# Own buffers for the squares of the last two chunks of a gated recurrent block

### What is the reference?

```python
xn = _layernorm(x)                          # x: (1, 2048, 512)
# attention part: H = 16 heads of D = 128, K = 4 lags
q, k, v = (conv(silu(xn @ W)) for W in (Wq, Wk, Wv)); z = xn @ Wz
q, k = rope(q), rope(k); q, k = q / norm(q), k / norm(k)
for s in range(K):
    gate = sigmoid(lag(a, s) * b)
    out = out + (sum(q * lag(k, s)) * scale * gate)[..., None] * lag(v, s)
rms = rsqrt(mean(out * out, axis=-1) + 1e-6)   # the mean runs over all heads
s = (out * rms * norm_w * silu(z)) @ Wout
# feed-forward part, weights reduced to their signs
hidden = relu(xn @ sign(up).T * up_scale)
g = silu(hidden @ sign(down).T * down_scale * output_scale)
y = x + s * g
```

### What was edited?

The squares of chunks 62 and 63 are written to the two halves of `swapped_q`, and their DMAs read from there. The square of these two chunks has no wait on the DMA of the chunk before. Chunks 0 to 61 are as they were.

```diff
+    late_sq = [swapped["q"][:, i, :] for i in range(2)]
...
-        def add_squares(g, k):
+        def add_squares(g, k, squares=out_sq[:, :]):
             wait(pool, out_sq_done, k + 1)
             pool.sem_inc(sq_asked, 1)
-            nc.gpsimd.dma_start(sq_sum[:, cols(g)], out_sq[:, :], accum_op=ALU.add).then_inc(sq_added, 16)
+            nc.gpsimd.dma_start(sq_sum[:, cols(g)], squares, accum_op=ALU.add).then_inc(sq_added, 16)
...
-        for g in (1, 2, 3):
-            add_squares(g, NC - 4 + g)
+        add_squares(1, NC - 3)
+        add_squares(2, NC - 2, late_sq[0])
+        add_squares(3, NC - 1, late_sq[1])
...
-        def square_out(k):
+        def square_out(k, to=None):
             wait(act, o_done, k + 1)
-            wait(act, sq_added, 16 * k)
-            nc.scalar.activation(out_sq[:, :].rearrange("p (a n) -> p a n", a=2), out_sums, ACT.Square
+            if to is None:
+                wait(act, sq_added, 16 * k)
+                to = out_sq[:, :]
+            nc.scalar.activation(to.rearrange("p (a n) -> p a n", a=2), out_sums, ACT.Square
                                  ).then_inc(out_sq_done, 1)
...
-        square_out(NC - 2)
+        square_out(NC - 2, late_sq[0])
...
-        square_out(NC - 1)
+        square_out(NC - 1, late_sq[1])
```

### Where does the old version spend its time?

How to read it: one execution, slowest core, us unless ns; L and a number is a source line. 1 busy time by engine, 2 the same in 40 slices (tenths; PEclk the granted TensorE clock), 3 DMA queues, 4 the chain that set the end, 5 groups by cost and what they waited for, 6 DMA issues and landing times.

```text
span 1365.6 us, 23197 instructions
## 1 busy us (share of the span) xinstructions
PE 1342.8 (98%) x6824; PEld 1136.1 (83%) x6824; DVE 985.0 (72%) x1529; ACT 745.5 (55%) x2209; POOL 361.6 (26%) x508
## 2 busy tenths in 40 slices
PE   6999999999999999999999999998999999999998
PEld 5788888888888888888888888887888888888887
DVE  7898999989999899998999999995122223334432
ACT  5666666666666666566665666665543444432221
POOL 6134243343434333343333334333000000000001
PEclk9999999999999999999999999999999999999999
DMA  8233434334343433443433434335511101165544
GB/s 290 63 79 87 98 81 111 94 86 101 78 113 90 92 94 86 109 101 82 97 97 90 101 86 107 76 76 137 183 65 26 41 21 47 47 193 193 165 138 144
DMA packets 123419, 138.81 MB, mean 102 GB/s; under 512 B 30704, under 2 KB 67568, under 8 KB 123120
## 3 DMA queue, kind: packets, MB, share of 16 engines
q1 hardware_dynamic: 114160, 121.48, 31.1%
q0 software_dynamic: 9216, 16.78, 7.1%
HBM read 62.58 MB, written 25.30 MB: 64 GB/s over the span
## 4 chain that ended last, share of the span: by engine, by line
PE 96%; DMA 1%; DVE 1%; ACT 1%; POOL 1%; issue 0%; SPq 0%; POOLq 0%; DVEq 0%; ACTq 0%
PE bank L909 50%; PE bank L1411 12%; PE bank L1214 9%; PE bank L1201 8%; PE bank L962 4%; PE bank L984 4%; PE bank L973 4%; PE bank L950 2%; PE bank L899 1%; DMA sq_sum<-out_sq 1%; PE bank L886 0%; DMA up_raw<-in_x 0%; PE bank L925 0%; PE bank L117 0%; DVE y_k L753 0%
## 5 line engine op out<-in xcount | busy, mean ns | idle before, releaser
L645 ACT ACTIVATE bank<-bank 128x128 f32<-128x128 f32 x512 | 134.7, 263 | 92.1 <-PE bank L973 91.9
L753 DVE SCALAR_TENSOR_TENSOR y_q<-u_q,cw_q,y_q 128x512 f32<-128x512 f32 x192 | 144.2, 751 | 38.6 <-ACT y_q L610 31.1
L1190 DVE TENSOR_TENSOR hid_lo<-relu,hid_hi 128x512 fp32r<-128x512 f32 x64 | 44.3, 693 | 170.7 <-ACT hid_hi L1182 170.6
L753 DVE SCALAR_TENSOR_TENSOR y_k<-u_k,cw_k,y_k 128x512 f32<-128x512 f32 x192 | 145.2, 756 | 28.0 <-ACT y_k L610 21.1
L753 DVE SCALAR_TENSOR_TENSOR y_v<-u_v,cw_v,y_v 128x512 f32<-128x512 f32 x192 | 144.4, 752 | 6.9
L503 POOL TENSOR_TENSOR rq_win<-rq_win,const 128x32 f32<-128x32 f32 x64 | 27.5, 430 | 451.7 <-DMA rq_win<-rq_scratch 451.7
L487 POOL TENSOR_TENSOR rnorm<-norms,neg_half 128x8 f32<-128x8 f32 x64 | 111.9, 1749 | 9.9 <-POOL norms L483 8.9
L1178 ACT ACTIVATE relu<-bank,us_sb 128x512 f32<-128x512 f32 x64 | 44.1, 689 | 121.1 <-PE bank L1201 121.1
L1302 ACT ACTIVATE hid_hi<-o_raw 128x512 fp32r<-128x512 f32 x64 | 40.2, 630 | 115.9 <-PE bank L1411 97.0
L1362 DVE TENSOR_TENSOR hid_lo<-o_raw,hid_hi 128x512 fp32r<-128x512 f32 x64 | 43.8, 690 | 79.9 <-ACT hid_hi L1302 79.9
L1411 PE MATMUL bank<-x_hi,hid_hi 128*128 128x512 f32 x256 | 99.6, 389 | 0.0
(11 more groups left out here) (186 smaller groups left out, 3483.7 us busy)
## 6 DMA issues: line engine op xcount, KB each, us to landing
swapped_q<-y_q SPq DMA_DIRECT2D x128, 128.0 KB, 2.3
swapped_k<-y_k SPq DMA_DIRECT2D x128, 128.0 KB, 2.3
o_scratch<-o_buf SPq DMA_DIRECT2D x64, 256.0 KB, 2.5
sq_sum<-out_sq POOLq DMA_DIRECT2D x64, 256.0 KB, 3.4
o_raw<-o_scratch SPq DMA_DIRECT2D x64, 256.0 KB, 3.9
raw_q<-in_wq SPq DMA_DIRECT2D x16, 256.0 KB, 3.1
raw_k<-in_wk SPq DMA_DIRECT2D x16, 256.0 KB, 3.6
raw_v<-in_wv SPq DMA_DIRECT2D x16, 256.0 KB, 4.3
```

The lines of the kernel that those rows point to most:

```text
L645: last = nc.scalar.activation(block_of, block_of, ACT.Square, accum_out=norms[:, g1 % 2, i * BC + b:i * BC + b + 1])
L753: nc.vector.scalar_tensor_tensor(y[n][:, g % 2, :], u[n][:, g % 2, i:i + CH], cw[n][:, bass.ds(h * TAPS + i, 1)], y[n][:, g % 2, :], ALU.m ...
L1190: nc.vector.tensor_tensor(hid_lo[:, j % HS, :], relu[:, j % 2, :], hid_hi[:, j % HS, :].bitcast(fp32), ALU.subtract).then_inc(hid_lo_done, 1)
```

### How fast was the old version?

| quantity | value |
|---|---|
| median of 3 runs | 1365.18 us |
| lowest to highest | 1363.66 to 1366.58 us |
| the profiled execution, its own time | 1367.5 us |
| the profiled execution, its span | 1365.6 us |
| TensorE matmul busy | 1342.8 us, 98% |
| VectorE busy | 985.0 us, 72% |
| ScalarE busy | 745.5 us, 55% |
| GpSimd busy | 361.6 us, 26% |
| chain that ended last | PE 96%; DMA 1%; DVE 1%; ACT 1%; POOL 1% |
| `sq_sum<-out_sq` transfers | 64 of 256.0 KB, median 3.4 us to landing |

### Faster or slower?

About level: a run takes 0.35% less time than it did.

The kernel with the change took 1360.48 us (median of 7 runs, 1359.3 to 1360.83), the kernel before 1365.36 us (median of 7 runs, 1363.66 to 1366.58). The ratio is 0.9965, 95% interval 0.9956 to 0.9975: 4.9 us less. The profiled execution of after took 1360.12 us with a span of 1358.3 us, that of before 1367.5 us with a span of 1365.6 us.

A forecast was written before the change was run, and what follows sets the result against it. The prediction took TensorE to bound the kernel, except for its stall at the turn to feed-forward. 3.4 us of stall and 3.0 us of slow stretch gave 6.4 us: 1365.18 - 6.4 = 1358.8 us, range 1357.0 to 1361.8.

The forecast's parts named there:

- The bound: At the turn to feed-forward, TensorE stands still 3.81 us for chunk 62's square, which waits 3.44 us for chunk 61's DMA.
- Where the stall would end: Ahead of the last sum of values: square ends near 949.9, not 953.26; 3.4 us come off, 0.4 us stays.
- The second term: Behind the stall, sum of values and 24 down matmuls run 3.0 us slow, apparently at TensorE's lower clock; this goes.
- The next dependency: At up(0, 4): third weight group's signs ready near 953.5, needed at about 956.3; at the bound 4.8 us still left.
- The rival: Chunk 62's DMA overlaps weight loads, holds third weight group beyond 962 us, TensorE stalls longer: about 1368 us, chance 0.02.

### Why was the prediction right?

**The bound.** I said that TensorE, the limit of the whole kernel, was itself waiting at one place, between the last two chunks of attention and the feed-forward part, for the square of chunk 62, and that square for the transfer of chunk 61's squares out of the shared buffer. That wait is the main cause of the 4.9 us gained (1365.36 to 1360.48 us), and it is shown: with the full change and only this one wait put back the kernel took 1366.07 us, ratio 1.0 (0.9991 to 1.0009) to the kernel before; with only chunk 62's square in its own place it took 1361.02 us, ratio 0.9962 (0.9949 to 0.9975), the whole gain.

**Where the stall would end.** I put the square right behind the multiply into `o_buf` and left 0.4 us of stall ahead of the last sum of values. The trace after has the square 0.02 us behind the multiply and a stall of 0.40 us. This step was right.

**The second term.** I said that the matmuls behind the stall ran slow because the stall lowered TensorE's clock, and that this would go as well. The mechanism holds: the granted clock was 0.50 behind the stall before and is 1.00 throughout after. The kernel before with its stall filled by 16 spare matmuls, and the wait still in place, ran that stretch at a clock of 1.00 and was 2.1 us faster than the unchanged kernel beside it (1364.03 against 1366.16 us, ratio 0.9984, 0.9976 to 0.9993). One part of the term was read too high: I set the 2.10 us of the slow sum of values against 0.90, but behind the 0.40 us of stall that stay it takes 1.14.

**The step that missed: the size.** I forecast 6.4 us off, 3.4 for the stall and 3.0 for the slow stretch, hence 1358.8 us; 4.9 us came off, and 1360.48 was measured. By the medians both terms were too large. The lower clock is worth 2.1 us, and by estimate up to 2.6, as the filling ran up to 0.46 us longer than the stall would have. The stall is worth the rest: the kernel with only chunk 62's square moved is 3.0 us below the filled one (1361.02 against 1364.03), of which up to 0.46 us is that overrun, so 2.5 to 3.0 us. Together they are 5.1 us on that chip. The sum is the firmer reading, as 6.4 us lies outside the interval of the measured gain, 3.4 to 6.0 us. The split is less firm: by its interval the filled kernel gains 1.0 to 3.3 us, which does not exclude 3.0.

**Why the size was off.** The terms were read from one execution, and it was a dear one: it took 1367.5 us, above every one of the three timed runs of before that I had (1363.66 to 1366.58). Take the stretch from the first matmul of `up(0, 3)`, ahead of the stall, to the start of `up(0, 4)`, behind the slow matmuls. In that execution it took 15.24 us, after the change 9.07: 6.17 us, nearly the 6.4 I had summed. An execution of the kernel with the wait put back took 13.26 us there, so that the same wait cost only 4.19 us: the transfer was shorter, 6.48 us instead of 7.13, and so was the slow stretch. I took the sum of a dear execution off the median of the others, and the range was wide enough for that. The runs of the kernel before show a spread that goes with the clock: of 23 on one chip, the 7 with a mean granted clock of 0.997 have a median of 1367.1 us, the 8 with 0.999 one of 1365.4 us.

**The next dependency.** I named the signs of the third weight group as what might take some back, and at worst saw 4.8 us left. They were ready at 952.31, 3.1 us before TensorE came to them at 955.46 (I had put them near 953.5). Nothing was given back there. The rival, a load held up by the overlapping transfers until it made the kernel slower, did not come either: the signs waited for the multiply and not for the load. Chunk 61's transfer still took 6.8 us after the change, but nothing waits for it any more.

**What I had not asked: why the transfer was late.** The transfer that the square waited for took 7.1 us with 2 MB of weights requested ahead of it. With half of these requested after the last stores, and no buffer of its own for the square, it took 3.3 us and the kernel 1360.95 us, ratio 0.9962 (0.9949 to 0.9974). The change removes the wait; the wait cost something only because of that second MB of traffic.

### What carries over to other kernels?

- A kernel whose bounding engine is busy 98% can still hold a stall worth removing, here 4.9 us of 1365 with what hangs on it, at the seam between two stages: look there for the one instruction that a buffer's transfer holds back, and take the buffer from a tile that has just gone out of use, or move bulk loads behind the transfer.
- A stall of TensorE can cost itself and a slow stretch behind it, as those of 3.1 to 3.8 us did here; one of 0.40 us left the clock at 1.00. If the stall can't be removed, matmuls put in the gap can save the second part, here 2.1 us.
- When terms are read from one trace, compare that execution's own time with the timed runs first. If it lies above them, take the terms whose length can vary, a transfer under load or a stretch at the lower clock, as upper bounds.

### What did the hardware show that I had not expected?

- The same wait, in the kernel before and in the one with the full change and the wait put back, led to slow stretches of different length: the 24 down matmuls took 7.25 us behind a stall of 3.81 us and 5.98 us behind one of 3.11 us, against 5.45 us at the full clock. In both the 8 matmuls of the sum of values right behind the stall took 2.10 us, against 0.90 behind the filled stall. What sets when the clock comes back was not tried.
- The three kernels without the long stall (the full change, chunk 62's square alone moved, and half of the weights requested later) all have 9.07 us from the first matmul of `up(0, 3)` to the start of `up(0, 4)`. In this stretch the variation sits in the transfer and the clock, not in the engines' own work. A second variation lies ahead of it: in the six traces `up(0, 3)` starts between 946.39 and 947.87 us, and of these 1.5 us, 1.1 are already there some 60 us into the execution. Its cause was not looked for.
- An accumulating transfer of 256 KB took 3.3 us behind two weight loads of 512 KB, about the median of all 64 such transfers of the kernel before (3.4 us), and 6.4 to 7.1 us behind four. Only these lengths are shown, not how the queues share.
